# Layer-0 bias moved from vector adds into TensorE matmuls, with other loads, splits and weight sums reordered, in an eight-core graph kernel

### Which function is being tuned?

```python
h = relu(layernorm(x))                       # x: 16 x 512 x 256, float32
x = x + (adj @ h) @ W0 + b0                  # layer 0, adj: 512 x 512
h = relu(layernorm(x))
h0 = h
for _ in range(3):                           # layer 1, a gated step
    a  = adj @ h                             # a_in and a_out are both adj @ h here
    av = concat([a, a])
    z  = sigmoid(av @ w3.T + w3_b + h @ u3.T + u3_b)
    r  = sigmoid(av @ w4.T + w4_b + h @ u3.T + u3_b)
    hv = tanh(av @ w5.T + w5_b + (r * h) @ u5.T + u5_b)
    h  = (1 - z) * h + z * hv
x = x + h
```

### What was edited?

The bias is loaded onto 64 partitions in place of 128. Its hi part fills partitions 0 to 31 and its lo part partitions 32 to 63; a constant 64x128 matrix of 1/32 multiplies it, so that one 64x256 matmul puts hi + lo into a PSUM tile. Eight such matmuls (four tiles for each of two rows) stand in the middle of the first sum and start the PSUM banks; the eight GpSimd adds of the bias go. The load queue takes x, adjacency, x, adjacency, bias, adjacency, adjacency. The last two slices of the first sum are taken bank by bank, and `project` for row 0 takes one lo pass early. The three gate sums are issued in a row and earlier, and four weight splits of ScalarE and GpSimd move.

```diff
--- before.py
+++ after.py
@@ -60,7 +60,13 @@
         w_sum = sb("w_sum", [P, 6, J, D])
         w_hi = sb("w_hi", [P, 6, J, D], F32R)
         w_lo = sb("w_lo", [P, 6, J, D], F32R)
-        bias_row = sb("bias_row", [P, D])
+
+
+        SHARES = 2 * SQUARE
+        bias_raw_row = sb("bias_raw_row", [SHARES, D])
+        bias_parts = sb("bias_parts", [SHARES, D], F32R)
+        equal_shares = sb("equal_shares", [SHARES, P])
+        shares = sb("shares", [SHARES, P], F32R)
         bias_raw = sb("bias_raw", [P, 2, 3, J])
         gate_bias = sb("gate_bias", [P, 3, J])
 
@@ -109,6 +115,7 @@
         opposite_moved = [sem(f"opposite_moved{c}") for c in range(BACKS)]
         x2_squared, x2_moved = sem("x2_squared"), [sem(f"x2_moved{s}") for s in range(ROWS)]
 
+        shares_ready, bias_hi_ready, bias_ready = sem("shares_ready"), sem("bias_hi_ready"), sem("bias_ready")
         zeroed, ident_ready, consts_ready = sem("zeroed"), sem("ident_ready"), sem("consts_ready")
         adj_hi_ready = [sem(f"adj_hi_ready{k}") for k in range(T)]
         adj_lo_ready = [sem(f"adj_lo_ready{k}") for k in range(T)]
@@ -117,8 +124,8 @@
         w_lo_ready = [sem(f"w_lo_ready{w}") for w in range(6)]
         gate_bias_ready = sem("gate_bias_ready")
 
-        stats_ready, var_ready, vareps_ready, rstd_ready, shift_ready, xn_ready, xb_ready, x2_ready = (
-            sem(f"{k}_ready") for k in ("stats", "var", "vareps", "rstd", "shift", "xn", "xb", "x2"))
+        stats_ready, var_ready, vareps_ready, rstd_ready, shift_ready, xn_ready, x2_ready = (
+            sem(f"{k}_ready") for k in ("stats", "var", "vareps", "rstd", "shift", "xn", "x2"))
 
         adj_done, proj_done, turned = sem("adj_done"), sem("proj_done"), sem("turned")
         hu_done, r_done, z_done, v_done = (sem(f"{k}_done") for k in ("hu", "r", "z", "v"))
@@ -206,10 +213,12 @@
                 sp.dma_start(adj_raw[:, k, :], adj_t[k]).then_inc(adj_loaded[k], 16)
 
             load_x(0, 0)
+            load_adj(0)
             load_x(0, 1)
-            for k in range(T):
-                load_adj(k)
-            sp.dma_start(bias_row[:], l0_bias.partition_broadcast(P)).then_inc(bias_row_loaded, 16)
+            load_adj(1)
+            sp.dma_start(bias_raw_row[:], l0_bias.partition_broadcast(SHARES)).then_inc(bias_row_loaded, 16)
+            load_adj(2)
+            load_adj(3)
             load_x(1, 0)
             sp.dma_start(w_sum[:, W0], l0_weight).then_inc(w_loaded[W0], 16)
             load_x(1, 1)
@@ -264,6 +273,7 @@
         def _(pool):
             pool.memset(ident[:], 0.0).then_inc(zeroed, 1)
             pool.memset(minus_half[:], -0.5).then_inc(consts_ready, 1)
+            pool.memset(equal_shares[:], 1.0 / SQUARE).then_inc(consts_ready, 1)
             pool.wait_ge(zeroed, 1)
             pool.affine_select(out=ident[:], in_=ident[:], compare_op=ALU.not_equal, fill=1.0, base=0,
                                pattern=[[-1, P]], channel_multiplier=1).then_inc(ident_ready, 1)
@@ -284,40 +294,37 @@
                 pool.wait_ge(w_loaded[w], 16)
                 pool.dma_start(w_sum[:, w], gate_weights[g, 1], accum_op=ALU.add).then_inc(w_sum_ready[w], 16)
 
-            def add_bias(s, b):
-
-                pool.wait_ge(xn_ready, T * s + HALF * (b + 1))
-                for t in range(b * HALF, (b + 1) * HALF):
-                    ins = pool.tensor_tensor(xs[s][:, t, :], xs[s][:, t, :], bias_row[:], ALU.add)
-                ins.then_inc(xb_ready, 1)
-
-            pool.wait_ge(consts_ready, 1)
+            def bias_rest():
+                low = slice(SQUARE, SHARES)
+                pool.wait_ge(rstd_ready, J)
+                pool.wait_ge(bias_hi_ready, 1)
+                pool.tensor_tensor(bias_parts[low, :], bias_raw_row[low, :], bias_parts[low, :].bitcast(F32),
+                                   ALU.subtract).then_inc(bias_ready, 1)
+
+            pool.wait_ge(consts_ready, 2)
             inverse_std(0, 0)
             inverse_std(0, 1)
+            bias_rest()
+            pool.wait_ge(bias_ready, 1)
             adj_rest(2)
-            pool.wait_ge(bias_row_loaded, 16)
-            add_bias(0, 0)
             inverse_std(1, 0)
             weight_rest(pool, W0)
-            add_bias(0, 1)
             inverse_std(1, 1)
+            gate_sum(W4, 1)
+            gate_sum(W3, 0)
+            gate_sum(W5, 2)
 
             pool.wait_ge(nat_lo_ready, T * 2)
-            add_bias(1, 0)
-            add_bias(1, 1)
+            weight_rest(pool, U3)
             inverse_std(2, 0)
-            gate_sum(W4, 1)
             inverse_std(2, 1)
-            gate_sum(W3, 0)
 
             pool.wait_ge(nat_lo_ready, T * 2 + T)
-            weight_rest(pool, U3)
+            weight_rest(pool, W4)
             pool.wait_ge(h_lo_ready, J)
-            weight_rest(pool, W4)
             inverse_std(3, 0)
             inverse_std(3, 1)
             weight_rest(pool, W3)
-            gate_sum(W5, 2)
             pool.wait_ge(gate_bias_loaded, 16)
             pool.tensor_tensor(gate_bias[:], bias_raw[:, 0], bias_raw[:, 1], ALU.add).then_inc(gate_bias_ready, 1)
 
@@ -375,14 +382,18 @@
                 pe.wait_ge(w_hi_ready[w], 1)
                 pe.wait_ge(w_lo_ready[w], 1)
 
+            def project_bias(s):
+                for t in range(T):
+                    pe.matmul(proj_bank[s][t // HALF][:, (t % HALF) * D:(t % HALF + 1) * D], shares[:], bias_parts[:],
+                              start=(t % HALF == 0), stop=False, skip_group_check=True)
+
             def project(s, t, k, i):
 
 
                 to = proj_bank[s][t // HALF][:, (t % HALF) * D:(t % HALF + 1) * D]
                 rows, columns = ((a_hi, w_hi), (a_lo, w_hi), (a_hi, w_lo))[i]
                 return pe.matmul(to, rows[s][:, k, tile(t)], columns[:, W0, k, :],
-                                 start=(k == 0 and i == HIHI and t % HALF == 0),
-                                 stop=(k == J - 1 and i == LOHI and t % HALF == HALF - 1), skip_group_check=True)
+                                 start=False, stop=(k == J - 1 and i == LOHI and t % HALF == HALF - 1), skip_group_check=True)
 
             def mixed_ready(q, j):
                 pe.wait_ge(a_hi_ready, J * q + j + 1)
@@ -499,13 +510,18 @@
                 return mix(0, 0, j, k, i, start=(k == 0 and i == HIHI), stop=(k == T - 1 and i == HILO))
 
 
-            for k in range(T):
-                for i in (HIHI, LOHI):
+            for k in range(HALF):
+                for i in (HIHI, HILO, LOHI) if k == 0 else (HIHI, LOHI, HILO):
                     for j in range(J):
                         first_mix(k, i, j)
-                for j in range(J if k < HALF else 0):
-                    first_mix(k, HILO, j)
+            pe.wait_ge(shares_ready, 1)
+            pe.wait_ge(bias_ready, 1)
+            for s in range(ROWS):
+                project_bias(s)
             for j in range(J):
+                for k in range(HALF, T):
+                    for i in (HIHI, LOHI):
+                        first_mix(k, i, j)
                 for k in range(HALF, T):
                     mm = first_mix(k, HILO, j)
                 mm.then_inc(adj_done, 1)
@@ -519,18 +535,20 @@
                         mm.then_inc(adj_done, 1)
 
             pe.wait_ge(w_hi_ready[W0], 1)
-            for i in (HIHI, HILO):
-                if i == HILO:
-                    pe.wait_ge(w_lo_ready[W0], 1)
-                for k in range(J):
-                    if i == HIHI:
-                        pe.wait_ge(a_hi_ready, k + 1)
-                    for t in range(T):
-                        project(0, t, k, i)
+            for k in range(J):
+                pe.wait_ge(a_hi_ready, k + 1)
+                for t in range(T):
+                    project(0, t, k, HIHI)
+            pe.wait_ge(a_lo_ready, 1)
+            for t in range(T):
+                project(0, t, 0, LOHI)
+            pe.wait_ge(w_lo_ready[W0], 1)
+            for k in range(J):
+                for t in range(T):
+                    project(0, t, k, HILO)
             pe.wait_ge(a_lo_ready, J)
             for t in range(T):
-                for k in range(J):
-                    mm = project(0, t, k, LOHI)
+                mm = project(0, t, J - 1, LOHI)
                 if t % HALF == HALF - 1:
                     mm.then_inc(proj_done, 1)
             mix_half(0)
@@ -606,8 +624,6 @@
             def slot(c):
                 s = c % 2
                 split_mixed(2 + c, 0)
-                if c == 0:
-                    split_weight(W3)
                 split_mixed(2 + c, 1)
                 for j in range(J):
                     act.wait_ge(hu_done, J * c + j + 1)
@@ -663,10 +679,14 @@
 
             act.wait_ge(ident_ready, 1)
             act.activation(table_probe[:], ident[:, 0:1], ACT.Sigmoid)
+            act.wait_ge(consts_ready, 2)
+            act.activation(shares[:], equal_shares[:], ACT.Copy).then_inc(shares_ready, 1)
+            split_adj(0)
             norm_first(0, 0)
```

(31 more changed lines are left out.)

### What did one profiled run look like?

How to read it: one execution, slowest core, us unless ns; L and a number is a source line. 1 busy time by engine, 2 the same in 40 slices (tenths; PEclk the granted TensorE clock), 3 DMA queues, 4 the chain that set the end, 5 groups by cost and what they waited for, 6 DMA issues and landing times.

```text
span 151.8 us, 2570 instructions; the slowest of 8 cores (151.2 to 151.8 us)
## 1 busy us (share of the span) xinstructions
PE 143.0 (94%) x662; PEld 116.4 (77%) x662; DVE 109.8 (72%) x229; ACT 76.5 (50%) x138; POOL 32.2 (21%) x52
## 2 busy tenths in 40 slices
PE   4879899999988999999999999999999999999990
PEld 5757889888766788878887888788878888888980
DVE  0877989989789796977758959179492594463884
ACT  3373336565584762854347634457344393133731
POOL 1209959539320022000500003100022000000000
PEclk9999999999999999999999999999999999999999
DMA  4889200910431003210121100311003210030003
GB/s 126 185 264 328 103 4 3 114 23 2 78 86 41 9 9 87 52 52 13 40 69 49 45 13 25 78 47 52 9 4 86 52 52 17 0 140 0 0 4 138
DMA packets 10078, 9.48 MB, mean 62 GB/s; under 512 B 2320, under 2 KB 7312, under 8 KB 10064
## 3 DMA queue, kind: packets, MB, share of 16 engines
q1 hardware_dynamic: 8992, 7.88, 18.3%
q0 software_dynamic: 1072, 1.44, 5.8%
HBM read 4.59 MB, written 1.05 MB: 37 GB/s over the span
## 4 chain that ended last, share of the span: by engine, by line
PE 80%; DMA 8%; issue 3%; ACT 2%; DVE 2%; POOL 1%; SPq 1%; DVEq 0%; ACTq 0%; POOLq 0%
PE ps_a L359 24%; PE ps_z L369 7%; PE ps_z L368 6%; PE ps_z L370 6%; PE ps_v L368 6%; PE ps_v L369 6%; PE ps_v L370 6%; DMA staging<-adj_t 5%; PE ps_r L359 4%; PE ps_r L369 3%; PE ps_r L368 3%; PE ps_r L370 3%; DMA w_sum<-gate_weights 3%; PE ps_z L383 2%; PE ps_v L383 2%
## 5 line engine op out<-in xcount | busy, mean ns | idle before, releaser
L339 POOL DMA_DIRECT2D staging<-staging x16 | 7.9, 499 | 64.3 <-DVE staging L793 64.3
L584 ACT ACTIVATE a_hi<-ps_a 128x512 fp32r<-128x512 f32 x14 | 8.2, 596 | 17.8 <-PE ps_a L359 17.8
L359 PE MATMUL ps_a<-adj_hi,nat_hi 128*128 128x512 f32 x56 | 16.1, 400 | 0.9 <-ACT adj_hi L556 0.8
L754 DVE TENSOR_TENSOR a_lo<-ps_a,a_hi 128x512 fp32r<-128x512 f32 x14 | 9.5, 687 | 9.3 <-ACT a_hi L584 9.3
L359 PE MATMUL ps_a<-adj_lo,nat_hi 128*128 128x512 f32 x56 | 15.7, 399 | 0.0
L359 PE MATMUL ps_a<-adj_hi,nat_lo 128*128 128x512 f32 x56 | 15.5, 396 | 0.0
L821 DVE TENSOR_TENSOR r<-ps_r,hu 128x512 f32<-128x512 f32 x12 | 8.2, 687 | 8.5 <-PE ps_r L370 8.5
L623 ACT ACTIVATE r<-r,gate_bias 128x512 f32<-128x512 f32 x12 | 8.4, 721 | 11.5 <-DVE r L821 11.5
L845 DVE TENSOR_TENSOR v<-v,z 128x512 f32<-128x512 f32 x10 | 6.9, 692 | 9.0 <-ACT v L649 8.8
L359 PEld LDWEIGHTS ps_a<-adj_hi,nat_hi 128*128 128x128 f32 x56 | 10.3, 188 | 4.0 <-issue 1.7
L649 ACT ACTIVATE v<-ps_v,gate_bias 128x512 f32<-128x512 f32 x10 | 6.9, 688 | 11.4 <-PE ps_v L370 11.4
(11 more groups left out here) (109 smaller groups left out, 343.0 us busy)
## 6 DMA issues: line engine op xcount, KB each, us to landing
staging<-staging SPq DMA_DIRECT2D x60, 32.0 KB, 1.9
xs<-x SPq DMA_DIRECT2D x4, 256.0 KB, 5.3
staging<-adj_t SPq DMA_DIRECT2D x4, 256.0 KB, 7.5
outs<-xs SPq DMA_DIRECT2D x32, 32.0 KB, 1.9
w_sum<-gate_weights SPq DMA_DIRECT2D x3, 256.0 KB, 8.8
w_sum<-gate_weights POOLq DMA_DIRECT2D x3, 256.0 KB, 4.4
staging<-staging POOLq DMA_DIRECT2D x20, 32.0 KB, 1.8
w_sum<-u_weights SPq DMA_DIRECT2D x2, 256.0 KB, 8.6
```

The source lines that it names most:

```text
L339: pool.dma_start(landed_square(e, (e + 2) % G), state_square(e, (e + 2) % G)).then_inc(opposite_moved[c], 16)
L359: return pe.matmul(mix_bank[q][j][:], rows[s][:, k, tile(j)], columns[:, k, :], start=start, stop=stop, skip_group_check=True)
L584: act.activation(to, sums, ACT.Copy).then_inc(a_hi_ready, 1)
L754: dve.tensor_tensor(to, sums, high.bitcast(F32), ALU.subtract).then_inc(a_lo_ready, 1)
```

### How long did it take before?

| | |
|---|---|
| time, median of 3 runs | 155.17 us (153.03 to 155.33) |
| profiled execution, its own time | 153.41 us |
| its span on the slowest core | 151.8 us |
| TensorE busy in the span (PE) | 143.0 us, 94% |
| VectorE (DVE), ScalarE (ACT), GpSimd (POOL) busy | 109.8, 76.5, 32.2 us |
| granted TensorE clock | 1.0 in the core shown |

### What did the forecast say?

TensorE, busy for 94% of the span, was taken to bound the kernel. +1.0 - 0.9 - 0.35 - 0.1 gave about -0.35 us, so 154.8 us, lowered to 154.5 for earlier runs down to 153.03; range 152.4 to 155.8 us.

### Faster or slower?

The edit cost 0.98% of the run time.

| | before | changed |
|---|---|---|
| time, median | 153.78 us (20 runs) | 154.94 us (20 runs) |
| ratio of the changed to before | | 1.0098, 95% interval 1.0078 to 1.0118 |
| span of the slowest core in the profiled execution | 151.8 us | 153.4 us |

The change makes the kernel about 1% slower: 1.5 us of the 153.78 by the ratio, 1.2 us by the two medians. A single disturbed execution of the kernel before can be 13 us longer, so the ratio and not a single time is the result. Here is the page of the changed kernel: first the busy time of the engines, then the shares of the chain that ended last.

The account below looks back on a forecast made before the run.

Parts of the forecast that it names:

- The strongest way to the other side: Start: the bias lands late, stalls ScalarE's normalisation and splits of slices 2 and 3, TensorE waits 1 us; about 156 us.
- The eight bias matmuls in the first sum: Start, on TensorE's path: eight added matmuls of 256 columns at 0.13 us each cost about 1.0 us.
- The early gate sums: First slot: summing early ends two waits, 0.4 us for the last gate half's split and 0.5 us for the reset product.
- Layer 1's first four matmuls: Layer 1's start: 1.35 us against 1.0 at full pace; VectorE's normalisation, freed of bias adds, should fill most, 0.35 us.
- The sum ended bank by bank: Ahead of the projection: the 0.4 us wait shortens only by 0.1 us, as the second bank's split still takes 0.61 us.
- +1.0 for the start: Start: the forecast sum's only added cost, the eight bias matmuls, about 1.0 us.
- -1.35 for the rest: The forecast sum's three gains: -0.9 in the first slot, -0.35 at layer 1's first matmuls, -0.1 ahead of the projection.

### Why was the prediction wrong?

The prediction was 154.5 us with a step of -0.35 us. The time of 154.94 us lies inside its range, but the kernel became slower by 0.98%, where a slightly faster one was forecast. That the time itself came so close is luck: it was reckoned from a base of 155.17 us, the median of three runs, and the kernel before has a median of 153.78 us over twenty.

**The main cause: one ScalarE split moved ahead of the critical one.** In ScalarE's list the change puts the split of a gate weight, W4, ahead of the split of row 1's sum in layer 0, for which TensorE waits. W4's halves are added by a DMA that GpSimd issued only at 19.2 us and that landed at 24.9 us. ScalarE stood idle for 4.04 us and did not start the split of the sum, whose first half was there from about 23.6 us (an estimate); TensorE waited 0.9 to 1.7 us, depending on the core, ahead of row 1's projection, its product with W0. With that one split back in its old place, and everything else of the change kept, the kernel took 152.97 us, 0.9951 of the kernel before (0.991 to 0.9993), where the changed kernel takes 1.0098 of it. With the split left early but W4's sum issued one GpSimd instruction sooner, at 16.9 us, the weight was there at 21.0 us and the kernel took 152.79 us, 0.9956. So the loss comes from the early split meeting a late weight; either cure removes it.

**The step that failed.** The sum went through the waits that the trace of before showed and asked which of them would go. It did not ask which new wait a moved instruction can make: the four moved weight splits stood in it at nothing, without a reason. One of them cost 2.0 us by the medians, 2.3 by the ratios. The rows to cost it were there. On the slowest core of the kernel before (core 2) the gate sums took 4.4 to 5.0 us from issue to landing, and GpSimd was not free of row 1's inverse deviation until about 19.1 us; ScalarE split the first half of row 1's sum at 23.21 us, as soon as TensorE had it:

```profile
18.17 0.94 POOL L274 TENSOR_TENSOR rstd<-vareps,minus_half 128x2 f32<-128x2 f32 x1 [0.17 <-DVE vareps L711]
```

```profile
23.21 0.60 ACT L584 ACTIVATE a_hi<-ps_r 128x512 fp32r<-128x512 f32 x1 [2.52 <-PE ps_r L359]
```

19.1 + 5.0 + 0.6 for the split of W4 is 24.7 us, an estimate from these rows. That is 1.5 us after the first half of the sum is ready, and with its own split of 0.6 us behind it (25.3 us) it is 0.9 us after the 24.36 us at which TensorE began row 1's projection.

**The strongest way to the other side.** The prediction feared that the bias would land late and hold ScalarE and so TensorE in the start, for 1 us and a time of 156 us. The bias was not late: on core 3 ScalarE copied it at 8.95 us and then stood idle for 1.05 us for something else, the inverse deviation. The 1.5 us that made the kernel slower came more than ten microseconds later, at W4.

**The eight bias matmuls in the first sum, +1.0 us: wrong.** Their length was priced rightly (eight in 1.1 us, from 11.35 to 12.5 us), but they do not lengthen the path. Without them, in the kernel with the W4 split back, the time is 0.9954 of before against 0.9951 with them. TensorE waits there anyway for the splits of adjacency slices 2 and 3. The start did become about 1 us longer, as the forecast sum says, but that agreement is luck, as the reason is another. In the kernel before (core 3) ScalarE split slices 1, 2 and 3 back to back from 9.18 us on, and was done with them at 10.84:

```profile
9.18 1.66 ACT L556 ACTIVATE adj_hi<-staging 128x512 fp32r<-128x512 f32 x3
```

In the changed one it splits slice 1 at 8.41, but begins with slices 2 and 3 only at 11.22, behind the second half of x, whose inverse deviation is ready at 10.3:

```profile
10.40 0.91 ACT L588 ACTIVATE nat_hi<-xn,rstd 128x256 fp32r<-128x256 f32 x2 [1.05 <-POOL rstd L284]
11.22 1.14 ACT L574 ACTIVATE adj_hi<-staging 128x512 fp32r<-128x512 f32 x2
```

The second half of x is loaded third in place of second, and VectorE takes its statistics behind other work:

```profile
8.04 0.74 DVE L721 BATCH_NORM_STATS2 stats<-xs 128x6 f32<-128x256 f32 x2
```

Before, they began at 6.01 us. VectorE had no idle ahead of them on this core, but on core 4 of the changed kernel it waited 0.28 us for the load, until 8.19 us, so both reorderings may hold. Which of them costs how much was not run; that the matmuls are not the reason was.

**The early gate sums, -0.9 us: right in size, in part in its waits.** In the kernel with the W4 split back, with only the sum of W5's halves issued late again, the kernel took 153.52 us against 152.97: 0.9 us more by the ratios (1.0011 and 0.9951), 0.55 by the medians, and 1.0 us in the first slot of the traces. The wait for the reset product, 0.5 us, came back. The other one, for the rest of the split of W5, was forecast at 0.4 us and showed only 0.2 us on core 0.

**Layer 1's first four matmuls, -0.35 us: right in sign, too large.** They took 1.35 us before, 1.24 us in the changed kernel, so 0.1 us was won, and 1.09 us with the W4 split back. That it was the bias adds which had held them was not run.

**The sum ended bank by bank, -0.1 us: nothing to be seen.** The wait at row 0's projection for ScalarE's split of its sum is 0.4 us before and after.

Taken together: with the one split put back the ratio is 0.9951, about -0.75 us, and the forecast step of -0.35 us lies inside its interval. Its +1.0 for the start is near by luck; its -1.35 for the rest is near what the stages show, as from row 0's projection to the second slot's sum that kernel takes 1.4 us less than the kernel before, by the medians of the cores. What was missing is the early split.

### What carries over to other kernels?

An instruction with slack is still a wait for all that stand behind it in its engine's list: before an engine's work is moved ahead of the critical split or copy, compare when its input lands with when the critical input is ready. Where a consumer is moved up further than its producer, it can cost more than moving neither. And work added to the busiest engine can cost nothing where that engine waits: ask what it would do in that stretch without it.

### What did the runs show of the hardware?

The landing of the same 256 KB accumulating DMA from GpSimd varied. The sum of W4's halves took 4.0 to 4.6 us on the eight cores when issued at 16.7 to 17.2 us. Issued at 18.8 to 19.9 us it took 4.7 to 5.9 us alone and 5.3 to 6.1 us with two more behind it. In the kernel before, core 2, the sums took 4.4 us when issued at 24.6, 5.0 at 26.5 and 4.4 at 36.9. By the Trainium skill (DMA: Bandwidth & Descriptors, Anatomy of one DMA — SWDGE (gpsimd) path) a transfer issued by GpSimd takes about 2.0 us plus the bytes at 436 GB/s, which for 262,144 bytes is an estimate of 2.6 us; all runs here show more, and the measured times are the ones to use.

Why the issue at about 19 us is slow stays open, and no run tried it. It is not a later start: the DMA engines moved their first bytes 1.6 to 2.4 us after the issue both there and at 17 us. The difference lies at the end. In the kernel where W4 is summed alone (core 4), they moved 189 GB/s from 21.8 to 23.2 us and then only 10 GB/s until 24.6 us; all eight cores show such a tail, of 0.6 us or more. With the issue at 17 us cores 4 and 6 show none; on the others more bytes, in part of the next sums, moved at that time.
